# A graph layer with pre-normalisation: node means spread by two DMAs and a ScalarE copy in place of TensorE transposes

## The chip, the core and the metric

The kernel runs on one core of a Trainium2 chip. Five engines work side by side, each on its own list of instructions: PE (TensorE, matrix products; its weight loads are shown apart as PEld), DVE (VectorE), ACT (ScalarE), POOL (GpSimd) and SP (SyncE, which here only issues DMAs). They wait for each other by semaphores. SBUF is the working memory with 128 partitions, PSUM the memory into which TensorE writes, DRAM the memory outside. The metric is the time on the device in microseconds (us), lower is better.

## What is computed

The reference, cut to what matters (50000 nodes of 512 features, 12500 edges, all float32):

```python
def _layernorm(x, axis=-1, eps=1e-05):
    m = jnp.mean(x, axis=axis, keepdims=True)
    v = jnp.var(x, axis=axis, keepdims=True)
    return (x - m) / jnp.sqrt(v + eps)

def layer(h, w, src, dst):
    summed = jax.ops.segment_sum(h[src], dst, num_segments=h.shape[0])
    deg = jax.ops.segment_sum(jnp.ones_like(dst, dtype=h.dtype), dst, num_segments=h.shape[0])
    neighbor_mean = summed / jnp.maximum(deg, 1.0)[:, None]
    message = jnp.concatenate([h, neighbor_mean], axis=-1)
    return jax.nn.relu(jnp.einsum('of,nf->no', w, message))

h = jnp.maximum(_layernorm(x, axis=-1), 0.0)
out = x + layer(h, w, src, dst)
```

## The kernel before

The kernel has an **edge stage** and a **node stage**. The edge stage takes 98 tiles of 128 edges: rows of x are gathered, normalised, turned by TensorE (L1245), summed over runs of equal targets by scans on VectorE (L1032), multiplied by the neighbour half of the weights in 12 products of 512 columns per tile (L1209, L1210, L1212: each float32 value is split into a high and a low part, and three of the four partial products are made), and stored in DRAM.

The node stage takes 391 tiles of 128 nodes (the last has 80) in **groups** of U = 3 tiles: 130 whole groups and one of a single tile. Per group SP loads x twice, once with nodes on the partitions (`xn`, six buffers, which share a tensor that the profile calls d_all) and once turned, with features on the partitions (`x_turned`, three buffers). Since relu((x - m) / s) is relu(x - m) / s, the product is made from relu(x - m), and the standard deviation comes in at the end. The steps of a group g, with their lines:

- **Statistics.** DVE takes `bn_stats` of two of the three tiles (L885) and `bn_aggr` (L894), ACT the sums of the third (L609, L611, L613, L616: "the moments"). Mean and variance go into `n_mv`, one node per partition. ACT takes the square root (L629).
- **Chain.** Six small VectorE instructions of three columns, each of which waits for the one before it (L905, L918, L921, L923, L925, L927), then L937, make scale factors out of the variance. Two of the intermediate values lie in PSUM (`n_root`, `n_std`), the others in `n_small` in SBUF.
- **Means.** In `x_turned` the nodes lie along the columns, so their means are needed as a row on every partition. TensorE does it: three transposes (L1230) of a mean column broadcast over 128 columns into the PSUM tensor `ps_m`.
- **Centre** (DVE, L950): `ps_c` = `x_turned` - `ps_m`, 1536 columns. **High part** (ACT, L644): `h_hi` = relu(`ps_c`). **Low part** (DVE, L961): `h_lo`.
- **Products** (PE): 12 of 512 columns per tile, 36 per group.
- **End of a tile**: DVE adds the gathered edge row (L1144, `a_out`), ACT takes the relu (L736), POOL adds x (L556) and gathers the rows for a later tile (L545). SP stores a group when its three tiles are added (L375).

Every engine's order is written out by hand in functions `node_step(it, k)` and `node_group(it, s)`; nothing is scheduled. A body has 18 tiles (six groups); the first body is written out, then a loop repeats it, then the rest is written out again. The steps of one group are spread over several positions. On each engine at the positions of group g (k // U = g): PE makes the means of group g + 1 and then the products of g. DVE centres g + 1 at the first tile, makes the low part of g + 1 at the second, aggregates g + 2 and runs the chain of g + 1 at the third. ACT takes moments of g + 2, then the high part of g + 1 at the first tile and the root of g + 2 at the third. The end of tile k - 1 stands at position k on DVE, ACT and POOL. SP, at group s, loads x of group s + 5 once the store of s - 1 has landed, stores s, and loads `x_turned` of s + 4.

The first six tiles of the node stage ("the lead", k < 2 * U) have an order of their own, since POOL can gather only after all edge rows have landed:

```python
LATE_PARTS = {U: (0,), U + 1: (1, 2), U + 2: (3, 4)}
# ACT, node_step
if lead and k < U:
    n_stash(k)
elif lead:
    for done in LATE_PARTS[k]:
        n_relu_step(0, done)
```

The statistics of groups 0 and 1 are taken in the last tiles of the edge stage (`e_left(it, k)` is the number of edge tiles that are left).

Of the kernel before, what the change touches and what calls it, by code (L numbers as in the profile page):

```python
# [5 lines left out]
F32 = mybir.dt.float32  # L6
# [10 lines left out]
def build(nc, x, xt, src, dst, wt, out):  # L17
# [30 lines left out]
    ssrc_dram = nc.dram_tensor("sorted_src", [EP, 1], I32, kind="Internal").ap()  # L48

# [5 lines left out]
    with ctx:  # L55
# [62 lines left out]
        n_mv = sb("n_mv", [P, 3, U, 2])  # L118
# [28 lines left out]
        n_root, n_std = ps_a[1][:, 0:U], ps_a[1][:, U:2 * U]  # L147
# [64 lines left out]
        xt_loaded = [sem(f"xt_loaded{k}") for k in range(3)]  # L212
        n_means = sem("n_means")
# [76 lines left out]
        def _(sp):  # L290
# [45 lines left out]

            def store_edges(it, k):
# [9 lines left out]
                if isinstance(it, int) and it >= EAHEAD:  # L347

                    s = it - EAHEAD
                    if k == 0 and s < XR - 1:  # L350
                        load_group(0, s)
                    elif k == EB // 2 and s < 3:
                        load_turned(0, s)

# [4 lines left out]
            def node_group(it, s):  # L359

                b, ks = later((it, s), XR, XR - 1)
# [13 lines left out]
                sp.dma_start(out_grid[:, bass.ds(t0, U), :], xn[:, s, :, :]).then_inc(n_stored[s], 16)  # L375
                if g_inside(it, s + 4):
# [12 lines left out]
        def _(pool):  # L389
# [192 lines left out]
            loop(pool, NT, NB, node_step, 2 * U + 2)  # L582
# [4 lines left out]
        def _(act):  # L587
# [12 lines left out]
            def n_moments(it, g):  # L600
# [4 lines left out]
                place, mv = xn[:, g, U - 1, :], n_mv[:, g % 3, U - 1, :]  # L605
# [12 lines left out]
            def n_sqrt(it, g):  # L618
# [8 lines left out]
                if rows == P:  # L627
                    act.wait_ge(n_moment, (it * XR + g) * 4 + 4)
                nc.scalar.activation(n_small[0:rows, g % 3, 0, 0:u], n_mv[0:rows, g % 3, 0:u, 1], ACT.Sqrt,  # L629
                                     bias=eps[0:rows, 0:1]).then_inc(n_sd, 1)  # L630

# [73 lines left out]
            def edge_step(it, k):  # L705
# [11 lines left out]
                if left == 7:  # L717
                    n_moments(0, 0)
                elif left == 5:
                    n_sqrt(0, 0)  # L720
                elif left == 4:
                    n_moments(0, 1)
                elif left == 3:
                    n_high(0, 0)
                elif left == 2:
                    n_sqrt(0, 1)

            loop(act, TE, EB, edge_step, EB + 1)
# [15 lines left out]
            def node_step(it, k):  # L744
# [15 lines left out]
            loop(act, NT, NB, node_step, 2 * U + 2)  # L760
# [4 lines left out]
        def _(dve):  # L765
# [121 lines left out]
            def n_aggr_step(it, g):  # L887
# [5 lines left out]
                for v in range(U - 1 if rows == P else 1):  # L893
                    last = nc.vector.bn_aggr(n_mv[0:rows, g % 3, v, :], n_bn[0:rows, g % 3, v, :])  # L894
# [12 lines left out]
            def n_chain_step(it, g):  # L907
# [5 lines left out]
                vr, q, c, r = (n_small[0:rows, g % 3, m, 0:u] for m in range(1, 5))  # L913
                var, root, std = n_mv[0:rows, g % 3, 0:u, 1], n_root[0:rows, 0:u], n_std[0:rows, 0:u]
# [171 lines left out]
            def edge_step(it, k):  # L1086
# [21 lines left out]
                if 3 <= left <= 2 * U + 2:  # L1108
                    n_stats_step(0, 2 * U + 2 - left)
                if left == U + 3:  # L1110
                    dve.wait_ge(n_stats, 2)
                    n_aggr_step(0, 0)
                elif left == 4:
                    n_center(0, 0)
                elif left == 3:
                    dve.wait_ge(n_stats, 4)
                    n_aggr_step(0, 1)
                    n_low(0, 0)

            loop(dve, TE, EB, edge_step, EB + 1)  # L1120
# [30 lines left out]
            def node_step(it, k):  # L1151

                if k % U == U - 1:
                    stats = it * (XR * 2) + (k // U + 3) * 2
                    dve.wait_ge(n_stats, min(stats, 2 * NG - 1) if isinstance(it, int) else stats)
                    n_root_step(it, k // U + 1)
                    n_aggr_step(it, k // U + 2)
# [11 lines left out]
                n_stats_step(it, k + 2 * U)  # L1169
# [9 lines left out]
            loop(dve, NT, NB, node_step, 2 * U + 2)  # L1179
# [4 lines left out]
        def _(pe):  # L1184
# [30 lines left out]
            def n_mean_rows(it, g):  # L1215

                if not g_inside(it, g):
                    return
                first = is_first(it) and g == 0
                it, g = later((it, g), XR, 0)  # L1220
                u, rows = g_shape(it, g)

                pe.wait_ge(n_aggr, it * XR + g + 1)
# [90 lines left out]
```

## Time and profile before

| | us |
|---|---|
| median of three runs | 1515.05 (1514.88 to 1515.81) |
| the profiled execution, its own time | 1516.99 |
| its span from first to last instruction | 1515.2 |
| PE busy | 1471.0 |
| DVE busy | 1346.0 |
| POOL busy | 1165.6 |
| ACT busy | 911.4 |

An execution is a little longer than the span of its instructions. The edge stage ends at about 348 us of the span, the node stage takes the rest. Busy time says only how full an engine is; the chain of waits says which work set the end, and the timeline of one group says how much room there is on each engine.

### The profile page before, as it was taken

How to read it: one execution, taken by the hardware profiler on the slowest of the kernel's cores; microseconds unless marked ns; L12 is line 12 of the kernel's file. 1: busy time of each engine (PE TensorE's matmuls, PEld its weight loads, DVE VectorE, ACT ScalarE, POOL GpSimd, SP SyncE). 2: the span in 40 equal slices, each digit the busy share in tenths (PEclk: the TensorE clock that was granted, in tenths of full speed). 3: DMA queues.
4: the chain of work that ended last, by engine and by line, in shares of the span. 5: the costliest groups of instructions: out<-in, count | busy, mean ns of one | idle time of the engine just before them, and what ended most of it. 6: DMA issues, size and time to landing. Idle time of an engine off the chain costs nothing.

```text
span 1515.2 us, 29351 instructions
## 1 busy us (share of the span) xinstructions
PE 1471.0 (97%) x6660; PEld 1170.8 (77%) x6660; DVE 1346.0 (89%) x3199; ACT 911.4 (60%) x1789; POOL 1165.6 (77%) x1220
## 2 busy tenths in 40 slices
PE   4999999999999999999999999999999999999997
PEld 3788888877777777777777777777777777777775
DVE  6999999998988888888888888888888888888885
ACT  3666666665566566656655665666566566656663
POOL 5777777744887888788878878887888788788886
PEclk9999999999999999999999999999999999999999
DMA  6676769854887887787788878777887887788773
GB/s 164 178 186 187 184 185 264 247 144 162 291 296 276 287 296 280 285 292 288 271 290 296 285 277 294 288 277 285 293 289 274 293 290 287 269 298 291 281 273 128
DMA packets 116511, 390.96 MB, mean 258 GB/s; under 512 B 34848, under 2 KB 35268, under 8 KB 116232
## 3 DMA queue, kind: packets, MB, share of 16 engines
q1 hardware_dynamic: 74056, 341.59, 63.1%
q0 software_dynamic: 42432, 49.12, 13.1%
q8 instruction: 8, 0.13, 0.0%
q14 instruction: 15, 0.12, 0.0%
HBM read 341.71 MB, written 128.39 MB: 310 GB/s over the span
## 4 chain that ended last, share of the span: by engine, by line
issue 29%; PE 23%; ACT 22%; DVE 21%; DVEq 3%; DMA 1%; ACTq 0%; POOL 0%; POOLq 0%; SPq 0%
ACT h_hi L644 11%; DVE a_out L1144 6%; PE ps_a L1209 6%; PE ps_a L1210 6%; ACT n_turn L609 6%; PE ps_a L1212 6%; PE ps_h L1245 2%; ACT n_turn L613 2%; DVE n_small L923 2%; ACT n_sum L611 2%; DVE ps_a L927 2%; DVE ps_a L905 1%; DVE n_small L921 1%; DVE n_small L925 1%; DVE n_small L937 1%
## 5 line engine op out<-in xcount | busy, mean ns | idle before, releaser
L556 POOL TENSOR_TENSOR d_all<-d_all,a_out 128x512 f32<-128x512 f32 x391 | 505.4, 1293 | 156.7 <-ACT a_out L736 139.6
L736 ACT ACTIVATE a_out<-a_out,n_small 128x512 f32<-128x512 f32 x391 | 281.6, 720 | 439.5 <-DVE a_out L1144 439.5
L545 POOL DMA_INDIRECT xe<-edge_rows,node_idx x391 | 400.2, 1023 | 69.2 <-issue 34.3
L1209 PE MATMUL ps_h<-w_hi,h_hi 128*128 128x512 f32 x1044 | 423.4, 406 | 0.0
L1210 PE MATMUL ps_h<-w_lo,h_hi 128*128 128x512 f32 x1044 | 412.1, 395 | 0.0
L961 DVE SCALAR_TENSOR_TENSOR h_lo<-ps_c,h_hi 128x1536 fp32r<-128x1536 f32 x131 | 229.0, 1748 | 69.6 <-ACT h_hi L644 69.6
L1212 PE MATMUL ps_h<-w_hi,h_lo 128*128 128x512 f32 x1044 | 285.9, 395 | 0.0
L1212 PEld LDWEIGHTS ps_h<-w_hi,h_lo 128*128 128x128 f32 x1044 | 195.8, 188 | 48.2
L950 DVE TENSOR_TENSOR ps_c<-x_turned,ps_m 128x1536 f32<-128x1536 f32 x131 | 228.7, 1746 | 2.3 <-PE ps_m L1230 1.5
L1210 PEld LDWEIGHTS ps_h<-w_lo,h_hi 128*128 128x128 f32 x1044 | 196.4, 188 | 42.1
L1209 PEld LDWEIGHTS ps_h<-w_hi,h_hi 128*128 128x128 f32 x1044 | 196.1, 188 | 41.2
L1209 PE MATMUL ps_a<-w_hi,h_hi 128*128 128x512 f32 x520 | 206.1, 396 | 2.2 <-DVE a_out L1144 2.2
L1210 PE MATMUL ps_a<-w_lo,h_hi 128*128 128x512 f32 x520 | 205.8, 396 | 0.0
L1144 DVE SCALAR_TENSOR_TENSOR a_out<-xe,n_small,ps_h 128x512 f32<-128x512 f32 x259 | 187.6, 724 | 7.1 <-PE ps_h L1212 5.1
L644 ACT ACTIVATE h_hi<-ps_c 128x1536 fp32r<-128x1536 f32 x131 | 187.4, 1431 | 0.9 <-DVE ps_c L950 0.9
L885 DVE BATCH_NORM_STATS2 n_bn<-d_all 128x6 f32<-128x512 f32 (+1 forms) x261 | 179.5, 688 | 0.0
L1209 PE MATMUL ps_a<-w_hi,op_hi 128*128 128x512 f32 x392 | 163.8, 418 | 2.3 <-DVE op_lo L1044 2.3
L1032 DVE TENSOR_TENSOR_SCAN agg<-goes_on,agg,ps_h 128x128 f32<-128x128 f32 x388 | 164.2, 465 | 1.2
L1210 PE MATMUL ps_a<-w_lo,op_hi 128*128 128x512 f32 x392 | 155.8, 397 | 0.0
L1212 PE MATMUL ps_a<-w_hi,h_lo 128*128 128x512 f32 x520 | 143.2, 397 | 0.0
L681 ACT ACTIVATE op_hi<-agg 128x512 fp32r<-128x512 f32 x98 | 62.0, 633 | 119.7 <-DVE agg L1032 119.7
L460 POOL DMA_INDIRECT xe<-x,edge_idx x92 | 97.7, 1062 | 40.8 <-issue 39.2
(106 smaller groups left out, 1997.1 us busy)
## 6 DMA issues: line engine op xcount, KB each, us to landing
d_all<-x SPq DMA_DIRECT2D x130, 768.0 KB, 4.5
x_turned<-xt SPq DMA_DIRECT2D x130, 768.0 KB
out<-d_all SPq DMA_DIRECT2D x130, 768.0 KB, 3.7
edge_rows<-a_out SPq DMA_DIRECT2D x98, 256.0 KB
xe<-edge_rows,node_idx POOLq DMA_INDIRECT x391, 2.8
d_all<-sorted_dst SPq DMA_DIRECT2D x16, 384.0 KB, 5.2
w_rows<-wt SPq DMA_DIRECT2D x2, 1024.0 KB, 7.3
xe<-x,edge_idx POOLq DMA_INDIRECT x92, 5.1
```

The costliest lines, as they stand in the source:

```text
L545: pool.indirect_dma_start(gathered[0:rows, r, :], None, a_dram, bass.IndirectOffsetOnAxis(node_idx[0:rows, (k // U) % 3, k % U:k % U + 1], 0),
L556: nc.gpsimd.tensor_tensor(place, place, y[0:rows, n_place(k), :], ALU.add).then_inc(n_added, 1)
L644: nc.scalar.activation(h_hi[:, g % 2, :, 0:u * rows], ps_c[:, :, 0:u * rows], ACT.Relu).then_inc(n_hi, 1)
L736: nc.scalar.activation(y[0:rows, n_place(k), :], y[0:rows, n_place(k), :], ACT.Relu, scale=n_small[0:rows, (k // U) % 3, 4, k % U:k % U + ...
L885: nc.vector.bn_stats(n_bn[0:rows, g % 3, u, :], xn[0:rows, g, u, :]).then_inc(n_stats, 1)
L950: nc.vector.tensor_tensor(ps_c[:, :, 0:u * rows], x_turned[:, g % 3, :, 0:u * rows], means, ALU.subtract).then_inc(n_centered, 1)
L961: nc.vector.scalar_tensor_tensor(out=h_lo[:, g % 2, :, 0:u * rows], in0=ps_c[:, :, 0:u * rows], scalar=0.0, in1=h_hi[:, g % 2, :, 0:u * ro ...
L1032: scanned = nc.vector.tensor_tensor_scan(agg[:, k % 3, c, :], goes_on[:, k % 2, :], ps_h[k % 2][:, c * P:(c + 1) * P], 0.0 if first else a ...
L1144: nc.vector.scalar_tensor_tensor(out=y[0:rows, n_place(k), :], in0=gathered[0:rows, k % 6, :], scalar=n_small[0:rows, (k // U) % 3, 5, k % ...
L1209: nc.tensor.matmul(ps[0:rows, :], hi[:, c, 0:rows], w_hi[:, w0 + c, :], start=(c == 0), stop=False)
L1210: nc.tensor.matmul(ps[0:rows, :], hi[:, c, 0:rows], w_lo[:, w0 + c, :], start=False, stop=False)
L1212: last = nc.tensor.matmul(ps[0:rows, :], lo[:, c, 0:rows], w_hi[:, w0 + c, :], start=False, stop=(c == FC - 1))
```

## The change

The means no longer pass through TensorE. SP writes the three mean columns of a group to DRAM (`keep_means`), and, when that has landed, reads them back with a broadcast onto all 128 partitions (`spread_means`), into a part of `w_rows`, which is free once the weights are split. ACT copies them from there into `ps_m` (`n_mean_copy`), from the order (node, tile) into (tile, node). To leave time for that, every statistics step moves one group earlier, so those of three groups are taken in the edge stage, and `n_mv` has six buffers in place of three. One value of the chain (`q`) moves from SBUF into PSUM. The first and last pieces of the ACT and DVE edge loops that are written out grow.

```diff
-        n_mv = sb("n_mv", [P, 3, U, 2])
+        n_mv = sb("n_mv", [P, XR, 2, U])
+        n_means_all = w_rows[:, 0:3, 0:GW]
...
-        n_root, n_std = ps_a[1][:, 0:U], ps_a[1][:, U:2 * U]
+        n_root, n_std, n_q = (ps_a[1][:, m * U:(m + 1) * U] for m in range(3))
...
+            def keep_means(it, g):
...
+                sp.wait_ge(n_sd, it * XR + g + 1)
+                sp.dma_start(means_dram[g % 3, 0:rows * u].rearrange("(p u) -> p u", u=u),
+                             n_mv[0:rows, g, 0, 0:u]).then_inc(means_kept, 16)
...
+            def spread_means(it, g):
...
+                sp.wait_ge(means_kept, (it * XR + g) * 16 + 16)
+                sp.dma_start(n_means_all[:, g % 3, 0:rows * u],
+                             means_dram[g % 3, 0:rows * u].partition_broadcast(P)).then_inc(means_spread[g % 3], 16)
...
             def node_group(it, s):
 
+                keep_means(it, s + 3)
                 b, ks = later((it, s), XR, XR - 1)
...
                 sp.dma_start(out_grid[:, bass.ds(t0, U), :], xn[:, s, :, :]).then_inc(n_stored[s], 16)
+                spread_means(it, s + 3)
                 if g_inside(it, s + 4):
...
+            def n_mean_copy(it, g):
...
+                act.wait_ge(means_spread[g % 3], (it * 2 + g // 3) * 16 + 16)
+                if not first:
+
+                    act.wait_ge(n_centered, it * XR + g)
+                nc.scalar.activation(ps_m[:, 0:u * rows].rearrange("p (u n) -> p u n", u=u),
+                                     n_means_all[:, g % 3, 0:u * rows].rearrange("p (n u) -> p u n", u=u),
+                                     ACT.Copy).then_inc(n_means, 1)
...
-                if left == 7:
-                    n_moments(0, 0)
-                elif left == 5:
-                    n_sqrt(0, 0)
-                elif left == 4:
-                    n_moments(0, 1)
+                if left in (14, 11, 8):
+                    n_moments(0, (14 - left) // 3)
+                elif left in (12, 9, 6):
+                    n_sqrt(0, (12 - left) // 3)
...
                 if k % U == 0:
-                    n_moments(it, k // U + 2)
+                    n_moments(it, k // U + 3)
                     n_high(it, k // U + 1)
                 if k % U == U - 1:
-                    n_sqrt(it, k // U + 2)
+                    n_sqrt(it, k // U + 3)
+                    n_mean_copy(it, k // U + 2)
...
-                if 3 <= left <= 2 * U + 2:
-                    n_stats_step(0, 2 * U + 2 - left)
-                if left == U + 3:
-                    dve.wait_ge(n_stats, 2)
-                    n_aggr_step(0, 0)
-                elif left == 4:
+                if 15 - 3 * U < left <= 15:
+                    n_stats_step(0, 15 - left)
+                if left in (13, 10, 7):
+                    g = (13 - left) // 3
+                    dve.wait_ge(n_stats, 2 * g + 2)
+                    n_aggr_step(0, g)
+                if left == 4:
                     n_center(0, 0)
...
-                n_stats_step(it, k + 2 * U)
+                n_stats_step(it, k + 3 * U)
...
             def node_step(it, k):
-                if k % U == 0:
-                    n_mean_rows(it, k // U + 1)
                 rows, g, u = n_rows(it, k), k // U, k % U
```

On SP, inside the loop of the node stage, one group reads before (`d_all<-x` is the load of x, `out<-d_all` the store):

```order
L326 DMA d_all<-x 128x1536
L374 REGISTER_ALU
L375 ISA
L375 DMA out<-d_all 128x1536
L334 ISA
L334 DMA x_turned<-xt 128x1536
```

and in the change:

```order
L350 DMA means_of_group<-n_mv 128x3
L331 ISA
L331 DMA d_all<-x 128x1536
L407 REGISTER_ALU
L408 ISA
L408 DMA out<-d_all 128x1536
L360 ISA
L361 DMA w_rows<-means_of_group 128x384
L339 ISA
L339 DMA x_turned<-xt 128x1536
```

The small store now stands ahead of the load of x, and the broadcast behind the store of the group, on the one queue.

On ACT, in the lead, from the root of group 3 to the first relus, it reads before (`he<-ps_a` is the stash of tile 2, `n_turn` and `n_sum` the moments, `a_out<-a_out,n_small` a relu):

```order
L629 ACTIVATE n_small<-n_mv,eps 128x3
L742 ACTIVATE he<-ps_a 128x512
L609 ACTIVATE n_turn,n_mv<-d_all 128x512
L611 ACTIVATE n_sum<-n_mv 128x1
L613 ACTIVATE n_turn,n_sum<-d_all,n_sum 128x512
L616 ACTIVATE n_mv<-n_sum 128x1
L644 ACTIVATE h_hi<-ps_c 128x1536
L736 ACTIVATE a_out<-a_out,n_small 128x512 x3
L629 ACTIVATE n_small<-n_mv,eps 128x3
L736 ACTIVATE a_out<-a_out,n_small 128x512 x3
```

and in the change:

```order
L663 ACTIVATE n_small<-n_mv,eps 128x3
L678 ACTIVATE ps_m<-w_rows 128x384
L792 ACTIVATE he<-ps_a 128x512
L643 ACTIVATE n_turn,n_mv<-d_all 128x512
L645 ACTIVATE n_sum<-n_mv 128x1
L647 ACTIVATE n_turn,n_sum<-d_all,n_sum 128x512
L650 ACTIVATE n_mv<-n_sum 128x1
L694 ACTIVATE h_hi<-ps_c 128x1536
L786 ACTIVATE a_out<-a_out,n_small 128x512 x3
L663 ACTIVATE n_small<-n_mv,eps 128x3
L678 ACTIVATE ps_m<-w_rows 128x384
L786 ACTIVATE a_out<-a_out,n_small 128x512 x3
```

The copy of the means of group 3 (the second `ps_m<-w_rows`) now stands between the relu of tile 2 and those of tiles 3, 4 and 5.

## Rows read from the trace of the kernel before

**Rows 1.** The page: busy time (share, instructions), and the chain by engine.
```profile
PE 1471.0 (97%) x6660; PEld 1170.8 (77%) x6660; DVE 1346.0 (89%) x3199; ACT 911.4 (60%) x1789; POOL 1165.6 (77%) x1220
...
issue 29%; PE 23%; ACT 22%; DVE 21%; DVEq 3%; DMA 1%; ACTq 0%; POOL 0%; POOLq 0%; SPq 0%
```
**Rows 2.** Chain in order of time, one group: start us, length us, what.
```profile
904.46 0.05 ACT a_out L736
...
907.03 1.44 ACT h_hi L644
...
912.41 0.76 DVE a_out L1144
913.20 0.04 ACT a_out L736
```
**Rows 3.** Timeline of PE, same group: start us, length us, instruction.
```profile
910.72 0.50 PE L1230 MATMUL ps_m<-ident,n_mv 128*128 128x128 f32 x3
...
910.98 0.48 PE L1209 MATMUL ps_h<-w_hi,h_hi 128*128 128x512 f32 x1
...
911.30 0.39 PE L1210 MATMUL ps_h<-w_lo,h_hi 128*128 128x512 f32 x1
...
911.53 0.39 PE L1209 MATMUL ps_h<-w_hi,h_hi 128*128 128x512 f32 x1
```
**Rows 4.** Timeline of ACT and DVE, same group; in brackets idle before, and releaser.
```profile
911.76 0.28 ACT L629 ACTIVATE n_small<-n_mv,eps 128x3 f32<-128x3 f32 x1
...
913.08 1.76 DVE L950 TENSOR_TENSOR ps_c<-x_turned,ps_m 128x1536 f32<-128x1536 f32 x1
...
913.20 0.73 ACT L736 ACTIVATE a_out<-a_out,n_small 128x512 f32<-128x512 f32 x1 [1.15 <-DVE a_out L1144]
```
**Rows 5.** Timeline of POOL and SP's queue, same group.
```profile
905.93 1.30 POOL L556 TENSOR_TENSOR d_all<-d_all,a_out 128x512 f32<-128x512 f32 x1
...
907.39 0.36 SPq L375 DMA_DIRECT2D out<-d_all  x1
...
911.24 0.35 SPq L326 DMA_DIRECT2D d_all<-x  x1
```
**Rows 6.** DMA issues: count, KB each, median us from issue to landing.
```profile
d_all<-sorted_dst SPq DMA_DIRECT2D x16, 384.0 KB, 5.2
```
**Rows 7.** Landing of the node stores, L375, from 500 to 1450 us.
```profile
DMA to landing us min/median/max: 3.6/3.7/4.1
```
**Rows 8.** Windows: one stretch of the node stage, last columns clock, DMA share, GB/s.
```profile
600.00:1400.00 800.00, 792.69 (x3523) 628.25 (x3522) 703.66 (x1451) 489.13 (x992) 645.35 (x633) 1.00 0.80 286
```
**Rows 9.** Groups of DVE from 520 to 1480 us: busy us, mean ns, idle before.
```profile
L923 DVE TENSOR_SCALAR n_small<-n_small 128x3 f32<-128x3 f32 x109 | 21.0, 193 | 3.8
L927 DVE RECIPROCAL ps_a<-n_small 128x3 f32<-128x3 f32 x109 | 20.1, 184 | 3.8
...
L921 DVE TENSOR_TENSOR n_small<-n_small,ps_a 128x3 f32<-128x3 f32 x109 | 17.3, 159 | 3.8
```
**Rows 10.** The same from 100 to 470 us, the edge stage's form of L923.
```profile
L869 DVE TENSOR_SCALAR e_small<-e_small 128x2 f32<-128x2 f32 x36 | 5.5, 153 | 0.0
```
**Rows 11.** Timeline of the lead: ACT, DVE, POOL and SP's queue.
```profile
365.28 0.28 ACT L629 ACTIVATE n_small<-n_mv,eps 128x3 f32<-128x3 f32 x1
...
376.12 1.44 ACT L644 ACTIVATE h_hi<-ps_c 128x1536 fp32r<-128x1536 f32 x1
```
**Rows 12.** The same lead on DVE.
```profile
368.33 3.82 DVE L923 TENSOR_SCALAR n_small<-n_small 128x3 f32<-128x3 f32 x1
```
**Rows 13.** The same lead on POOL and SP's queue.
```profile
368.34 3.78 POOL L556 TENSOR_TENSOR d_all<-d_all,a_out 128x512 f32<-128x512 f32 x3
...
369.68 0.34 SPq L375 DMA_DIRECT2D out<-d_all  x1
```
**Rows 14.** Timeline of PE in the last edge tiles.
```profile
331.56 0.66 PE L1245 MATMUL ps_h<-ident,he 128*128 128x128 f32 x4 [0.66 <-ACT he L667]
```
**Rows 15.** Timeline of PE at the last group.
```profile
1495.05 0.23 PE L1230 MATMUL ps_m<-ident,n_mv 80*128 80x80 f32 x1
```

More of the change, by code:

```diff
@@ L212, in build @@
         xt_loaded = [sem(f"xt_loaded{k}") for k in range(3)]
+        means_kept = sem("means_kept")
+        means_spread = [sem(f"means_spread{k}") for k in range(3)]
         n_means = sem("n_means")
@@ L353, in store_edges @@
                         load_turned(0, s)
+                    n = it * EB + k - (TE - 12)
+                    if 0 <= n and n % 3 == 0 and n < 3 * U:
+                        keep_means(0, n // 3)
+                    elif 0 <= n and n % 3 == 2 and n < 3 * U:
+                        spread_means(0, n // 3)
             EAHEAD = (TE - 6 * EB - 2) // EB
@@ L628, in n_sqrt @@
                     act.wait_ge(n_moment, (it * XR + g) * 4 + 4)
-                nc.scalar.activation(n_small[0:rows, g % 3, 0, 0:u], n_mv[0:rows, g % 3, 0:u, 1], ACT.Sqrt,
+                nc.scalar.activation(n_small[0:rows, g % 3, 0, 0:u], n_mv[0:rows, g, 1, 0:u], ACT.Sqrt,
                                      bias=eps[0:rows, 0:1]).then_inc(n_sd, 1)
+            def n_mean_copy(it, g):
+                if not g_inside(it, g):
+                    return
+                first = is_first(it) and g == 0
+                it, g = later((it, g), XR, 0)
+                u, rows = g_shape(it, g)
+                act.wait_ge(means_spread[g % 3], (it * 2 + g // 3) * 16 + 16)
[4 more added lines that the diff above has]
+                                     ACT.Copy).then_inc(n_means, 1)
             def n_high(it, g):
@@ L893, in n_aggr_step @@
                 for v in range(U - 1 if rows == P else 1):
-                    last = nc.vector.bn_aggr(n_mv[0:rows, g % 3, v, :], n_bn[0:rows, g % 3, v, :])
+                    last = nc.vector.bn_aggr(n_mv[0:rows, g, :, v], n_bn[0:rows, g % 3, v, :])
                 last.then_inc(n_aggr, 1)
@@ L912, in n_chain_step @@
                 u, rows = g_shape(it, g)
-                vr, q, c, r = (n_small[0:rows, g % 3, m, 0:u] for m in range(1, 5))
-                var, root, std = n_mv[0:rows, g % 3, 0:u, 1], n_root[0:rows, 0:u], n_std[0:rows, 0:u]
+                vr, c, r = (n_small[0:rows, g % 3, m, 0:u] for m in (1, 3, 4))
+                var, root, std, q = n_mv[0:rows, g, 1, 0:u], n_root[0:rows, 0:u], n_std[0:rows, 0:u], n_q[0:rows, 0:u]
                 base = (it * XR + g) * CHAIN
@@ L1213, in product @@
                 return last
[L1215 to L1223, printed above, removed]
-                if rows == P:
-                    pe.wait_ge(n_moment, (it * XR + g) * 4 + 4)
-                if not first:
-                    pe.wait_ge(n_centered, it * XR + g)
-                for v in range(u):
-                    last = nc.tensor.transpose(ps_m[:, v * P:v * P + rows], n_mv[0:rows, g % 3, v, 0:1].to_broadcast([rows, P]),
-                                               ident[0:rows, 0:rows])
-                last.then_inc(n_means, 1)
             def e_turn(it, k):
```

35 lines of the change are left out of this document (21 added, 14 removed).

## The prediction

> **What bounds the kernel now.** The page comes first. PE is busy 97% of the span, but the chain that ended last gives PE only 23%, ACT 22%, DVE 21% and "issue" 29% [rows 1]. A busy PE need not be the bound, so the next view is the chain in order of time, over one group of the node stage. The reader is to see that it never enters PE there: relu of ACT at 904.46, `h_hi` on ACT at 907.03, the last L1144 of the group on DVE at 912.41, the same relu at 913.20 [rows 2]. That is a ring of 8.74 us: L1144, relu (L736), the moments, `h_hi`, then on DVE `h_lo`, an L1144, the chain of small steps, and L1144 again.
>
> PE runs at nearly the same pace, and must be told apart. Its products start 0.23 us apart; the three transposes at 910.72 are followed by a product at 910.98 and the next not before 911.30 [rows 3]. From 910.72 to 911.30 is 0.58, where one product alone would take 0.23, so the transposes cost 0.58 - 0.23 = 0.35 us, say 0.34. PE needs 36 x 0.233 + 0.34 = 8.73 us per group, the ring 8.74. Both are full. Which one yields decides this case: with the ring in charge, taking 0.34 us from PE makes PE wait, no more.
>
> The room beside the ring: after the root at 911.76 ACT stands idle 1.15 us until the relu at 913.20, and DVE wants `ps_m` at 913.08 [rows 4].
>
> **The change, part by part.** I take 129 groups, and put the sum against the profiled execution (1516.99, span 1515.2); the three runs' median is 1.94 lower, and the difference carries over.
>
> *Transposes gone from PE, inside the loop:* 0.34 us x 129 = 44 us less work, at nothing gained, since the ring covers it. 0 us.
>
> *The copy on ACT, inside the loop.* Nothing of this shape is in the trace. Between the three-column root (0.28, [rows 4]) and the 1536 columns of `h_hi` (1.44, [rows 2]) a straight line gives 0.28 + 1.16 x 381 / 1533 = 0.57 us for 384 columns; the ends are 0.28 and 1.44. It falls into the 1.15 us of idle time [rows 4], which covers it; at 1.44 it would not, by 0.3 us a group, and that would be as rival B. Queued behind it on ACT is the relu of the group's last tile, which is on the ring. If the copy ends after 913.16, the ring grows.
>
> *When the broadcast lands.* The statistics of three groups ahead give `keep_means` its data at the root, about 912.0, far ahead of need. The broadcast is issued behind the store of the group, on the same queue, at 907.4, and is wanted by the copy one group of ACT's order later, at 912.04. Before, the load of x waits for that store and goes at 911.24, so the store takes 3.85 us with its wait [rows 5]; over the stage it lands after 3.6 to 4.1 [rows 7]. What the broadcast (192 KB, 128 pieces) adds is not in the trace. The nearest row is the broadcast of 384 KB in the edge stage, 5.2 us in all [rows 6]. Lower end: nothing, it lands with the store, 3.85. Upper end: wholly behind it, 3.85 + 5.2 = 9.05. A store of 768 KB takes 3.85 us in all, so 192 KB at the same pace are 0.25 x 3.85 = 0.96, and I take 4.8 us; it is nearest to the store's row, as the queue is the same.
>
> The ring that this makes: relu at 904.46, add of POOL from 905.93 to 907.23, store at 907.39 [rows 2, 5], landing L later, copy 0.6 with its wait, next relu. Its length is 2.93 + L + 0.6. It stays below 8.74 as long as L is below 5.2. With L = 4.8 it is 8.3: covered, 0 us. Past 5.2, a relu that is late by d lengthens the ring by d, and takes d from the wait of POOL's add, so d = (L - 5.2) / 2.
>
> *The small store* stands ahead of the load of x on SP, which goes about 1.2 us later (root at 911.76 plus 0.28 plus one issue, against 911.24 [rows 4, 5]). Groups of x are loaded five ahead and now needed three ahead, so a group of slack remains: 0 us. Its cost to the DMA engines is 128 pieces of 12 bytes; with the broadcast they must fit into the 20% that is free [rows 8].
>
> By the Trainium skill (DMA: Bandwidth & Descriptors, Anatomy of one DMA) a DMA takes about 2.0 us and its bytes at 436 GB/s. As an estimate from that page the store and the broadcast behind it, 983 KB, land after 4.3 us, and the ring would be 7.8; the same page has transfers below 512 bytes slow at DRAM, which speaks against `keep_means`. By either, the loop doesn't wait.
>
> *The temporary in PSUM.* L923 has a mean of 193 ns, its like in the edge stage, two columns in SBUF, 153 [rows 9, 10]. With its input in PSUM I expect some 165. L921, 159 now, writes PSUM; the row of the kind that writes PSUM from SBUF is L927 with 184 [rows 9], and I expect 178. Sum 343 in place of 352: -0.009 x 129 = -1 us. Ends: 153 + 159 gives -5.2, 193 + 184 gives +3.2.
>
> In the Trainium skill (VectorE: DVE Perf Modes, The TRN2 errata) an operand in PSUM has a fixed cost of 120 cycles where SBUF has 58. By that page, as an estimate, L923 would take 65 ns more and the stage 8 us. L921 reads a PSUM operand already and takes 159 ns, which is against it [rows 9].
>
> *The lead.* Once, L923 took 3.82 us, over exactly the 3.78 us in which POOL made three adds [rows 12, 13]. Out of SBUF, it should not wait for POOL, and 3.1 us of the lead would go (the next L1144 then waits for the first of the adds). But a new wait comes. The means of group 3 are spread behind the store of group 0, which waits for POOL's third add and was issued at 369.68 [rows 13]. On ACT their copy stands right after the root at 365.28 [rows 11], with the relus of tiles 3, 4 and 5 queued behind it, and the moments and `h_hi` of group 3 behind those. By my count the third add comes 0.5 us earlier than before (less of PE and of the wait for means, but a start that is 0.5 us later, below), the store at 369.2. Landing 369.2 + 4.8 = 374.0; copy to 374.6; three relus, some 0.65 apart, to 376.5; moments 1.93 (904.46 to 907.03 in [rows 2], less one relu of 0.64) to 378.5. So `h_hi` starts at 378.5 in place of 376.12 [rows 11]: **+2.4 us**. PE has nothing to do meanwhile, which costs nothing further, as the ring is what is late. Ends: L = 3.85 gives +1.4, L = 9.05 gives +6.6.
>
> *The edge stage.* Three groups of statistics in place of two, and all of them at tiles where DVE is still full. DVE work of 6 `bn_stats` in place of 4, and the moments on ACT three times in place of twice. Before, PE lost 0.66 us to a late `he` behind such moments [rows 14]. With three sets at tiles where DVE has no slack I expect it twice more, +1.3, against two sets of transposes less before the first node product, -0.7: about +0.5, already counted in the lead. Ends -1 and +3.
>
> *The end.* There the loop is written out, DVE is quicker, and PE was the bound: the last transposes run at 1495.05 without any idle time [rows 15]. Three groups at -0.34: -1.0 us. Ends 0 and -2.7 (eight groups).
>
> Sum: +2.4 - 1 - 1 = +0.4. Profiled 1517.4; median of the runs **1515.5**.
>
> **The rivals.**
> *A: PE is the bound after all.* If the DVE-ACT ring only keeps step with PE, the period falls to 8.40: -0.34 x 129 = -44, 1471. For it: PE 97% and 8.73 against 8.74. Against: the chain of waits stays on ACT and DVE for the whole group [rows 2], and PE has 23% of it in the span [rows 1], most of that outside the loop. Chance 0.04.
> *B: the broadcast lands late in every group*, and the copy takes the relu with it; it ends on the slow side. It decides from L = 5.2. The DMA engines are busy 80% already [rows 8], and 384 KB of broadcast took longer than 768 KB of store [rows 6, 7]. L = 5.5 gives d = 0.15, 129 x 0.15 = +19, 1534; L = 6 gives +52, 1567. Chance 0.20.
> *C: the small terms fall well.* L923 and L921 at their lower ends (-5.2), the lead at +1.4, the end at -1 or -2: 1509 to 1511. Chance 0.14.
> *D: the small terms fall badly.* PSUM at +3.2, lead and edge at +4 and more: 1521. Chance 0.07.
> *The move doesn't take place* where the ring is in charge: then PE's 44 us turn into waits; that is the forecast itself.
>
> **How the numbers follow.** The forecast's case has 0.55. Within 0.2% (3.0 us, about what a measurement of this kernel can tell from no change) lies most of it, 0.43, with 0.06 on either side. A and C are faster (0.18), but for 0.02 of C; B and D slower (0.27), but for 0.02. Faster 0.06 + 0.16 = 0.22; slower 0.06 + 0.25 = 0.31; same 0.47. The range reaches from C's low end, 1509, to B's L = 5.5, 1536; A and the far half of B are left out, some 0.15.
>
> **What would show it.** In the loop: period still 8.74 in the chain, through ACT and DVE; PE with about 0.3 us idle per group before its first product, where the transposes were, waiting for `h_lo`. The copy at 0.5 to 0.6 us, its waits on the broadcast small. In the lead: a wait of ACT of some 8 us for the broadcast of group 3, and L923 nowhere above 0.3 us. A copy that waits in every group, with a period of 8.9, would be B; a period near 8.4 would be A. The sum is also wrong if DVE's order holds a wait on PE that the profile puts down to issue.

## The result and the profile after

| | before | after |
|---|---|---|
| median of the runs, us | 1515.3 | 1658.79 (1651.93 to 1665.3) |
| ratio, 95% interval | | 1.0943 (1.0925 to 1.0962) |
| span of the profiled execution, us | 1515.2 | 1655.1 |

The forecast was 1515.5 with a range from 1509 to 1536. The change costs 143 us. The page of the profile comes first: DMAs, which had 1% of the chain that ended last [rows 1], now have 38%.

```profile
PE 1479.1 (89%) x6269; PEld 1156.2 (70%) x6269; DVE 1348.6 (81%) x3199; ACT 992.5 (60%) x1920; POOL 1159.2 (70%) x1220
...
DMA 38%; PE 18%; issue 16%; POOL 11%; ACT 9%; DVE 5%; SPq 1%; POOLq 1%; ACTq 0%; DVEq 0%
DMA w_rows<-means_of_group 28%; DMA means_of_group<-n_mv 9%; POOL d_all L590 6%; PE ps_a L1259 5%; PE ps_a L1260 5%; PE ps_a L1262 5%; POOL xe L579 5%; ACT a_out L786 3%; ACT h_hi L694 3%; PE ps_h L1276 2%; DVE a_out L1194 1%; ACT n_turn L643 1%; DVE agg L1083 1%; SPq L408 1%; ACT n_turn L647 1%
```

The waits of the whole span say who is held up: ACT's copy (L678) by the broadcast, the centring (L1001) by the copy, PE by the low part (us in total, times, longest).

```profile
ACT ps_m L678 <- DMA w_rows<-means_of_group: 229.4, 127, 10.4
...
DVE ps_c L1001 <- ACT ps_m L678: 172.8, 112, 6.3
PE ps_h L1259 <- DVE h_lo L1012: 143.0, 99, 8.9
```

The timelines of one group show it at work (in brackets idle before, and releaser). It is one of the slow groups: its broadcast goes out 1.46 us behind the store, where the median is 0.5, and its store and the next are 10.95 us apart, where the mean is 9.98. First ACT:

```profile
1010.18 0.28 ACT L663 ACTIVATE n_small<-n_mv,eps 128x3 f32<-128x3 f32 x1
1013.86 0.69 ACT L678 ACTIVATE ps_m<-w_rows 128x384 f32<-128x384 f32 x1 [3.41 <-DMA w_rows<-means_of_group]
1014.49 0.71 ACT L786 ACTIVATE a_out<-a_out,n_small 128x512 f32<-128x512 f32 x1
```

The same group on DVE:

```profile
1011.39 0.75 DVE L1194 SCALAR_TENSOR_TENSOR a_out<-xe,n_small,ps_a 128x512 f32<-128x512 f32 x1 [0.70 <-DVE n_small L988]
1014.70 1.76 DVE L1001 TENSOR_TENSOR ps_c<-x_turned,ps_m 128x1536 f32<-128x1536 f32 x1 [2.56 <-ACT ps_m L678]
```

And on SP's queue:

```profile
1005.65 0.36 SPq L408 DMA_DIRECT2D out<-d_all  x1
1007.11 0.34 SPq L361 DMA_DIRECT2D w_rows<-means_of_group  x1
...
1016.60 0.36 SPq L408 DMA_DIRECT2D out<-d_all  x1
```

The copy starts after 3.41 us of idle time and takes the relu with it: what the relu reads was ready at 1012.14, and the relu starts at 1014.49. The store follows the relu, and the next broadcast the store. Landing of L361 between 500 and 1450 us, from its own issue:

```profile
DMA to landing us min/median/max: 5.0/6.2/7.8
```

The window from 600 to 1400 us, columns as in [rows 8]:

```profile
600.00:1400.00 800.00, 708.89 (x2885) 549.10 (x2884) 629.72 (x1282) 485.05 (x962) 569.70 (x561) 0.97 0.89 274
```

The DMA engines are busier than before (0.89 against 0.80) and move less (274 against 286 GB/s, [rows 8]). The mean clock granted to TensorE is 0.97 of full speed here against 1.00 before; PE is not the bound in either, and now it is busy only 708.89 us of the 800. The profile page's DMA rows, as far as they matter (before, x landed after 4.5 us and the store after 3.7):

```profile
d_all<-x SPq DMA_DIRECT2D x130, 768.0 KB, 6.3
x_turned<-xt SPq DMA_DIRECT2D x130, 768.0 KB, 7.6
out<-d_all SPq DMA_DIRECT2D x130, 768.0 KB, 4.4
...
means_of_group<-n_mv SPq DMA_DIRECT2D x130, 1.5 KB, 4.9
```

So there are two suspects: a new ring (relu, add, store, broadcast, copy, relu), and DMAs that all became slower. The pace is told below by the mean distance of the group stores that start between 500 and 1450 us: the first and the last of 107 in the kernel before stand at 508.49 and 1447.86, 8.86 us apart in the mean; after, 95 from 509.55 to 1447.24, 9.98. Over 130 groups the difference of 1.12 is the whole 143 us.

### The profile page after: what moved, and what is told of

Same layout as the page of the kernel before. It is cut to its first block, busy times and chain, and to the rows that moved or that the text cites. A ratio compares the mean times of both kernels' runs of the same rounds, so it can differ in the third digit from the quotient of the medians.

```text
span 1655.1 us, 28993 instructions
## 1 busy us (share of the span) xinstructions
PE 1479.1 (89%) x6269; PEld 1156.2 (70%) x6269; DVE 1348.6 (81%) x3199; ACT 992.5 (60%) x1920; POOL 1159.2 (70%) x1220
## 4 chain that ended last, share of the span: by engine, by line
DMA 38%; PE 18%; issue 16%; POOL 11%; ACT 9%; DVE 5%; SPq 1%; POOLq 1%; ACTq 0%; DVEq 0%
DMA w_rows<-means_of_group 28%; DMA means_of_group<-n_mv 9%; POOL d_all L590 6%; PE ps_a L1259 5%; PE ps_a L1260 5%; PE ps_a L1262 5%; POOL xe L579 5%; ACT a_out L786 3%; ACT h_hi L694 3%; PE ps_h L1276 2%; DVE a_out L1194 1%; ACT n_turn L643 1%; DVE agg L1083 1%; SPq L408 1%; ACT n_turn L647 1%
## 5 line engine op out<-in xcount | busy, mean ns | idle before, releaser
L1259 PE MATMUL ps_h<-w_hi,h_hi 128*128 128x512 f32 x1044 | 436.5, 418 | 144.2 <-DVE h_lo L1012 143.0
L1260 PE MATMUL ps_h<-w_lo,h_hi 128*128 128x512 f32 x1044 | 426.2, 408 | 0.0
L1001 DVE TENSOR_TENSOR ps_c<-x_turned,ps_m 128x1536 f32<-128x1536 f32 x131 | 229.6, 1753 | 173.5 <-ACT ps_m L678 172.8
L1259 PEld LDWEIGHTS ps_h<-w_hi,h_hi 128*128 128x128 f32 x1044 | 203.0, 194 | 236.3 <-issue 176.2
L1262 PE MATMUL ps_h<-w_hi,h_lo 128*128 128x512 f32 x1044 | 294.6, 405 | 0.0
L1262 PEld LDWEIGHTS ps_h<-w_hi,h_lo 128*128 128x128 f32 x1044 | 203.6, 195 | 50.8
L1260 PEld LDWEIGHTS ps_h<-w_lo,h_hi 128*128 128x128 f32 x1044 | 203.7, 195 | 45.4
L678 ACT ACTIVATE ps_m<-w_rows 128x384 f32<-128x384 f32 x131 | 90.4, 690 | 229.5 <-DMA w_rows<-means_of_group 229.4
```

Source lines behind the costliest of these rows:

```text
L1001: nc.vector.tensor_tensor(ps_c[:, :, 0:u * rows], x_turned[:, g % 3, :, 0:u * rows], means, ALU.subtract).then_inc(n_centered, 1)
L1259: nc.tensor.matmul(ps[0:rows, :], hi[:, c, 0:rows], w_hi[:, w0 + c, :], start=(c == 0), stop=False)
L1260: nc.tensor.matmul(ps[0:rows, :], hi[:, c, 0:rows], w_lo[:, w0 + c, :], start=False, stop=False)
L1262: last = nc.tensor.matmul(ps[0:rows, :], lo[:, c, 0:rows], w_hi[:, w0 + c, :], start=False, stop=(c == FC - 1))
```

## The experiments

In this order: each part of the change alone or undone, each DMA alone, the ring, the pieces of the small store, and what more the kernel has in it. The kernel before took 1515.5 to 1516.1 in the same jobs.

**Temporary in PSUM alone** (in the kernel before).

```diff
-        n_root, n_std = ps_a[1][:, 0:U], ps_a[1][:, U:2 * U]
+        n_root, n_std, n_q = (ps_a[1][:, m * U:(m + 1) * U] for m in range(3))
```


> The kernel before with the temporary of the chain in PSUM and nothing else. I expect L923's like at about 165 ns, its one stall of 3.8 us in the lead gone, and 1515.3 - 3 - 1 = 1511 us. If a PSUM operand costs 65 ns more: 1520 us.

Measured 1510.7 (1509.84 to 1512.13), ratio 0.9965 (0.9951 to 0.9978). Groups of DVE from 520 to 1480 us:

```profile
L921 DVE TENSOR_TENSOR ps_a<-n_small,ps_a 128x3 f32<-128x3 f32 x108 | 18.0, 167 | 3.7
L923 DVE TENSOR_SCALAR n_small<-ps_a 128x3 f32<-128x3 f32 x108 | 17.4, 161 | 3.7
```

Against [rows 9] L921 has 8 ns more and L923 32 less: 0.024 x 129 = 3.1 us less. The single L923 of 3.82 us [rows 12] takes 0.16 now.

**Both DMAs left out**, the copy kept, no transposes.

```diff
-                keep_means(it, s + 3)
...
-                spread_means(it, s + 3)
...
-                act.wait_ge(means_spread[g % 3], (it * 2 + g // 3) * 16 + 16)
```


> Both small DMAs are left out; ACT still copies 384 columns of the same shape into PSUM, but from what lies in w_rows, so the centre step subtracts something that is not the means. TensorE makes no means. This is what the change would give with a broadcast that costs nothing. If the DVE-ACT ring is the bound, as I argued: 1508 to 1515 us, period 8.7. If TensorE was the bound (rival A): about 1471 us, period 8.4.

Measured 1511.35 (1510.6 to 1512.12), ratio 0.997 (0.9959 to 0.9981). The 44 us of transposes that PE lost bring nothing against the 1510.7 of the run before: the ring of ACT and DVE was the bound. The copy (668 ns in the mean), the statistics three groups ahead and the new edge loop cost nothing either. This is the floor for what follows.

**TensorE makes the means, both DMAs run beside it**, unused; SP waits for each small store and before it for the old broadcast.

```diff
+                for v in range(u):
+                    last = nc.tensor.transpose(ps_m[:, v * P:v * P + rows], n_mv[0:rows, g, 0, v:v + 1].to_broadcast([rows, P]),
+                                               ident[0:rows, 0:rows])
```


> TensorE makes the means again, by transposes, and ACT copies nothing; the two small DMAs of each group still run, on their places in the order of SP's queue, but no engine waits for the broadcast (SP waits for the small store ahead of the broadcast, and for an old broadcast ahead of the small store). Statistics three groups ahead and the temporary in PSUM stay. Theory 1: 1510 to 1530 us. Theory 2 (load on the DMA engines): over 1580 us.

Measured 1577.68 (1574.66 to 1580.19), ratio 1.0413 (1.0397 to 1.0429). Without anyone in the computation who waits for them, the DMAs cost over 60 us: the first suspect can't be alone. The chain has 57% on the store of the group:

```profile
DMA out<-d_all 57%; PE ps_a L1255 5%; PE ps_a L1256 5%; PE ps_a L1258 5%; SPq L331 3%; PE ps_h L1291 2%; POOL d_all L592 2%; POOL xe L581 2%; DMA d_all<-x 2%; DMA xe<-edge_rows,node_idx 1%; DVE agg L1079 1%; DVE e_bn L1019 1%; DVE a_out L1190 0%; ACT h_hi L690 0%; SPq L410 0%
```

**The broadcast ahead of the store** of the group, behind the load.

```diff
                 load_group(b, ks)
+                spread_means(it, s + 3)
...
-                spread_means(it, s + 3)
```


> The broadcast of group s + 3 is issued ahead of the store of group s, behind the load of x, and so no longer waits for the adds. Theory 1 (the ring relu, add, store, broadcast, copy, relu is what costs 143 us): the copy's waits nearly vanish and the period falls back to the DVE-ACT ring, 8.75 us, 1510 to 1535 us in all. Theory 2 (the DMA engines cannot carry the added packets, whatever waits for them): still above 1600 us.

Measured 1688.03 (1685.47 to 1694.33): worse. Waits of the whole span on SP's queue:

```profile
SPq L331 <- DMA out<-d_all: 426.5, 124, 5.3
SPq L361 <- DMA means_of_group<-n_mv: 365.4, 126, 4.6
```

SP now stands before the broadcast until the small store, issued just before, has landed, and the store of the group stands behind both. The ring is not broken, it runs through the small store: in the chain the small store has 25% and the broadcast 16%.

**Each DMA alone**, with a copy that waits for nothing and reads columns of `w_rows` that lie still.

```diff
+        other_rows = w_rows[:, 4:7, 0:GW]
...
-                act.wait_ge(means_spread[g % 3], (it * 2 + g // 3) * 16 + 16)
```


> The changed kernel with the broadcast DMA left out and the ScalarE copy fed from columns of the weights that lie still in SBUF, so the centring subtracts values that are not the means. Only the small store (128 pieces of 12 bytes per group) is left of the two DMAs, and no engine waits for it. Theory T2 (the DMA engines lose time to the added packets, the small store among them): 1540 to 1575 us, as the small store is half of the added packets, with the landings of x, x_turned and the gathers well above the 4.5 us of before. Theory T3 (a load of its own matters little; the time goes where SP waits for the small store before the broadcast, and where ScalarE waits for the broadcast): 1511 to 1516, as the kernel without both DMAs had 1511.

> The changed kernel with the small store left out; the broadcast reads 384 numbers of one row of x (the same 1536 bytes for all 128 partitions) at its old place in SP's queue, waits for no small store, and no engine waits for it: the copy reads other columns of SBUF, so the centring subtracts values that are not the means. T2 (load): 1540 to 1575. T3 (queue and wait): 1511 to 1516. In both, the broadcast's own landing tells whether it is slow by itself: at 5.5 us or more it is slow without the small store beside it.

> As the kernel with the broadcast alone, but the 128 partitions read 128 different rows of x, 1536 bytes each: same bytes, same number of pieces, no piece read twice. The centring again subtracts values that are not the means. If reading one place 128 times is what makes the broadcast slow, it lands here after some 4 us and the time is 1511 to 1516; if the number and size of the pieces is what counts, landing and time are those of the kernel with the broadcast alone, within 0.5 us and 4 us.

> The changed kernel with all its DMAs and all of SP's waits; only the copy on ScalarE waits for nothing, and reads columns of SBUF that lie still, so the centring subtracts values that are not the means. T1 (the ring relu, add, store, broadcast, copy, relu is the whole cost): 1511 to 1516. T2 and T3 (load, or SP's wait for the small store): 1560 to 1580, as the kernel in which TensorE made the means and both DMAs ran had 1578; what is left from there to 1659 is then the ring's.

Measured: small store alone 1546.22 (1541.53 to 1546.76); broadcast of one row alone 1515.59 (1513.57 to 1519.71); 128 different rows 1513.09 (1511.74 to 1517.33); both, copy free, 1575.84 (1572.63 to 1580.21). So 192 KB more per group cost 2 to 4 us, and 1.5 KB in pieces of 12 bytes cost 35 alone and 60 beside the broadcast (which there reads the bytes just written, and alone a row of x). The profile page's DMA rows with the small store alone:

```profile
q1 hardware_dynamic: 92872, 341.80, 71.2%
...
d_all<-x SPq DMA_DIRECT2D x130, 768.0 KB, 6.9
x_turned<-xt SPq DMA_DIRECT2D x130, 768.0 KB, 10.0
out<-d_all SPq DMA_DIRECT2D x130, 768.0 KB, 8.3
```

The group's store lands after 8.3 us where it was 3.7 [rows 7]. Since the next load waits for it, the queue settles in another rhythm. Timeline of SP's queue, same kernel:

```profile
1002.64 0.36 SPq L332 DMA_DIRECT2D d_all<-x  x1
1003.18 0.36 SPq L407 DMA_DIRECT2D out<-d_all  x1
1003.73 0.34 SPq L340 DMA_DIRECT2D x_turned<-xt  x1
1007.44 0.33 SPq L351 DMA_DIRECT2D means_of_group<-n_mv  x1
1011.81 0.36 SPq L332 DMA_DIRECT2D d_all<-x  x1
```

All three transfers of 768 KB go out within 1.1 us, where before the load went some 3.8 us behind the store [rows 5]. From 500 to 1450 us the store stands less than 1 us behind the load in 91 of 103 groups. The broadcast of one row landed after 5.8 us, that of 128 rows after 3.9, same bytes and pieces.

**Place or pieces** of the small store, and **the ring without it** (the copy waits again).

```diff
-                sp.dma_start(means_dram[g % 3, 0:rows * u].rearrange("(p u) -> p u", u=u),
-                             n_mv[0:rows, g, 0, 0:u]).then_inc(means_kept, 16)
+                sp.dma_start(means_dram[g % 3, 0:u].rearrange("(p u) -> p u", u=u),
+                             n_mv[0:1, g, 0, 0:u]).then_inc(means_kept, 16)
```


> The kernel with the small store alone, but of the 128 pieces only one is written (partition 0, 12 bytes); SP's order and its wait for the root ahead of the load of x are the same. The copy reads columns of SBUF that lie still, so the centring subtracts values that are not the means. Theory T4 (the cost of the small store is its place: SP waits for the root, the load of x goes out later and runs into the group's store): about 1546, as with 128 pieces, with the store of the group landing after some 8 us. Theory T5 (the cost is the 128 pieces themselves): 1511 to 1516, and the store lands after 3.7 to 4.3 us.

> The kernel with the small store alone, all 128 pieces, but issued behind the load of x and not ahead of it, so the load doesn't wait for the root. The centring again subtracts values that are not the means. T4 (place): 1511 to 1516. T5 (the pieces): about 1546.

> The kernel with the broadcast alone (it reads one row of x 128 times, no small store exists, the values are not the means), but the ScalarE copy waits for it, as in the changed kernel. The same without that wait had 1515.6. Theory T1 (ring relu, add, store, broadcast, copy, relu, longer by (L - 5.2) / 2 per group, L from the issue of the store to the landing of the broadcast): the broadcast landed 5.8 us after its issue, 0.4 to 0.8 behind the store's, so L is 6.2 to 6.6, 129 x 0.5 to 0.7 is 65 to 90 us, and the time 1575 to 1605. If the wait is hidden after all, 1515 to 1520, and the rest of the changed kernel's time is from the small store.

> As the kernel before this one, but the DMA that the copy waits for reads 128 different rows of x and not one row 128 times (values that are not the means). Without the wait it landed after 3.9 us. T1: L is 4.3 to 4.7, under the 5.2 at which the ring starts to count, so 1511 to 1518. A time near that of the kernel before this one would say that 5.2 is wrong, or that the landing grows once it is waited for.

Measured: one piece 1511.29 (1510.49 to 1511.63), so SP's wait for the root costs nothing. All pieces behind the load: 1614.87 (1611.67 to 1621.99), which is not the 1546 that either theory named; the place decides how dear the pieces are, and this one is worse. Why it is worse stays open. Ring with the broadcast of one row: 1576.86 (1576.3 to 1581.23), 61 us above the same without the wait. Ring with 128 different rows: 1525.04 (1524.24 to 1527.44), 12 above the same without the wait, and 7 above the range that was expected. The two broadcasts are issued 0.42 us behind the store in every group. Landing from its own issue, one row:

```profile
DMA to landing us min/median/max: 5.2/5.6/6.9
```

And 128 rows:

```profile
DMA to landing us min/median/max: 3.8/3.9/6.0
```

With L = 0.42 + 5.6 = 6.0 the prediction's (L - 5.2) / 2 gives 0.41 x 129 = 53 us, with L = 4.3 nothing. Measured are 61 and 12. The formula for the ring is within 8 and 12 us of the two. The second shows one source of the rest: there the copy still waited 35 times, for transfers that landed late, the lead's among them:

```profile
ACT ps_m L674 <- DMA w_rows<-x: 35.0, 35, 8.8
```

**What about the pieces.**

```diff
-    means_dram = nc.dram_tensor("means_of_group", [3, GW], F32, kind="Internal").ap()
+    means_dram = nc.dram_tensor("means_of_group", [3, P, F], F32, kind="Internal").ap()
...
-                sp.dma_start(means_dram[g % 3, 0:rows * u].rearrange("(p u) -> p u", u=u),
-                             n_mv[0:rows, g, 0, 0:u]).then_inc(means_kept, 16)
+                sp.dma_start(means_dram[g % 3, 0:rows, 0:U],
+                             n_mv[0:rows, g, 0, 0:U]).then_inc(means_kept, 16)
```


> The kernel with the small store alone, ahead of the load of x, 128 pieces of 12 bytes, but each piece goes to a row of its own, 2048 bytes from the next. The copy reads columns of SBUF that lie still, so the centring subtracts values that are not the means. If the cost of the small store (1546 against 1511) comes from pieces that meet in the same 1536 bytes: 1511 to 1516, and the store of a group lands after 3.7 to 4.3 us. If it comes from pieces this small, wherever they go: about 1546.

> As the kernel before this one, but the 128 pieces are 512 bytes each (64 KB, other data) and lie side by side. If small pieces are what costs: 1511 to 1516. If 128 further writes cost by their number: about 1546. The Trainium skill (DMA: Bandwidth & Descriptors) puts the bound for slow transfers at 512 bytes, and by it this kernel is in the clear and the two with 12 bytes are not.

> The changed kernel with both DMAs and all of SP's waits, but the pieces of the small store go to rows of their own (2048 bytes apart), the broadcast reads a row of x, and the ScalarE copy waits for nothing and reads columns that lie still (so the centring subtracts values that are not the means). Beside it stands the same with all pieces in one row, 1575.8. If the meeting of the pieces in 1536 bytes is the whole cost of the small store: 1514 to 1518, as the broadcast alone. If the mere number of pieces costs once the broadcast's are there too: 1530 to 1576.

> The changed kernel with nothing else changed but that the pieces of the small store go to rows of their own and the broadcast reads a row of x (values that are not the means); the copy waits for the broadcast, and SP waits for the small store before it issues the broadcast. If the pieces that meet are the whole rest: 1575 to 1580, as the ring without the small store (1576.9). If SP's wait for the small store has a part of its own: 1585 to 1625. If neither: near 1659.

Measured: apart 1510.86 (1509.77 to 1511.9), wide 1511.85 (1510.49 to 1512.9), apart with the broadcast, copy free, 1516.05 (1514.9 to 1527.57), the same with the copy waiting 1572.78 (1570.8 to 1574.34). The same 128 pieces of 12 bytes are free when each has a row of its own. The profile page of the kernel with pieces apart:

```profile
q1 hardware_dynamic: 92872, 341.80, 67.8%
...
d_all<-x SPq DMA_DIRECT2D x130, 768.0 KB, 4.8
...
out<-d_all SPq DMA_DIRECT2D x130, 768.0 KB, 3.9
```

The columns of q1 are packets, MB and share of 16 engines' span. Packets and bytes are those of the small store alone, to the digit; the time that the packets took is 67.8% of 1508.8, 1023 us per engine, against 71.2% of 1544.7, 1100.

The last kernel differs from the change in two things, the place of the pieces and the row that is broadcast (a row of x, and not the bytes that the small store has just written), and takes 86 us less. Its broadcast (L361, 500 to 1450 us) lands after 5.4 where that of the change does after 6.2:

```profile
DMA to landing us min/median/max: 5.0/5.4/5.9
```

No run takes these two things apart once the broadcast is there. Without it the place alone was changed, and brought the whole 35 us (1546.22 against 1510.86).

**The moments moved** behind the relu that follows the high part; with the temporary in PSUM, in the kernel before, and once without transposes and DMAs.

```diff
                 if k % U == 0:
-                    n_moments(it, k // U + 2)
                     n_high(it, k // U + 1)
+                if k % U == 1:
+                    n_moments(it, k // U + 2)
```


> The kernel before, with the temporary in PSUM (1510.7), and ScalarE's moments moved from ahead of the high part to behind the relu that follows it, where ScalarE stands idle 2.07 us and the moments take 1.93. The high part can start 0.9 us earlier. If the ring of VectorE and ScalarE sets the pace and TensorE needs 8.73 us a group with its transposes, the mean period falls from 8.86 towards 8.73: 1495 to 1505. If TensorE is not that close behind or something else takes over: 1509 to 1512.

> The kernel without transposes and without both DMAs (1511.35; the copy reads whatever lies in SBUF, so the centring subtracts values that are not the means), with the same move of ScalarE's moments. TensorE's need falls to 8.39 a group. If the ring was all that held the time, it falls well below 1511: 0.3 to 0.5 us a group, 1450 to 1475. If the ring shrinks by less: 1490 to 1500. This tells what the change could bring if the means came for nothing and the ring were shorter.

Measured 1497.95 (1497.32 to 1498.88), ratio 0.9883 (0.9867 to 0.99), faster than the kernels before and after, and 1457.54 (1457.3 to 1457.86). The stores stand 8.73 and 8.40 us apart (109 and 111 of them), just what PE needs with and without transposes by the prediction's count. The chain of the first:

```profile
PE 93%; DVE 3%; issue 1%; DMA 1%; ACT 1%; POOL 1%; DVEq 0%; POOLq 0%; SPq 0%; ACTq 0%
```

## Why the prediction was wrong

The 143 us by the runs: from 1515.3 to the floor, -4; both DMAs as load, with the small store's pieces apart, +5 (1511.35 to 1516.05); the copy's wait for the broadcast, +57 (to 1572.78); the pieces side by side and the broadcast reading them, +86 (to 1658.79). Only the third step is a single difference. The last step works through the ring as well, as the broadcast lands later in it. Either of two terms would have taken the time out of the range: the wait, with the pieces apart, gives 1572.78, and the small store alone 1546.22.

- **What bounds the kernel** was right: the ring of ACT and DVE, with PE just behind. Taking the transposes away changed nothing (1511.35 against 1510.7), and once the ring was shortened the same step was worth 40 us, of 44 predicted. Over all groups the gap is wider than in the one group that was read (8.74 against 8.73): the mean period was 8.86, since two of the six groups of a body take 9.37 and 8.89. That the two came out within 0.01 us of each other is owed to the group that was picked.
- **The copy**: 0.57 us expected, 0.69 measured (0.67 where it needn't wait). It would fit into its 1.15 us of idle time, if the broadcast were there.
- **The small store at 0 us: the step that failed, by omission.** It was looked at for its place in the queue and for its 128 pieces as a number. The text even wrote that slow small transfers speak against `keep_means`, and still put no price on it. Its place costs nothing there (one piece: 1511.29), nor does the number (apart: 1510.86). What costs is that the pieces share 1536 bytes of DRAM: 35 us alone (1546.22), and up to 86 with the broadcast that reads them and the copy that waits. The text had no rival for it; rival B got the direction but not the size.
- **The landing, L = 4.8: mis-sized.** In the change the broadcast is issued 0.5 us behind the store (median of 95 groups, 1.5 in the worst, where SP stood for the small store) and lands 6.2 later: L = 6.7, the copy starts 6.85 after the store in the mean. It was sized from the store's row, though the row of the same kind, a broadcast, stood beside it with 5.2 us [rows 6], and the bracket of 3.85 to 9.05 held the value. (That row has 16 transfers of the edge stage, and 4.4 us in the changed kernel: it is no sure guide either.) The ring was rightly drawn and rightly forecast to count from 5.2 us on: at 4.3 it cost 12 us, at 6.0 it cost 61.
- **The price of a late landing was too low.** With L = 6.7 the prediction's own formula gives 0.75 x 129 = 97 us; by it the time would have been some 1610. The rest is in the same ring. In the mean of 94 groups of the change it is 6.85 us from the store to the copy, 0.66 to the relu and 2.46 to the next store, together 9.97, the whole period. The formula lets the last part fall by half of the lateness, from 2.93 to 2.18, and it fell to 2.46. The mean period before was 8.86 and not 8.74, so the ring grew by 1.12 and not by 0.75. SP's wait for the small store has little part in it: the broadcast goes out 0.60 behind the store in the mean, and 0.50 in the kernel with the pieces apart. What differs is the landing, 6.2 against 5.4. How much of that is due to the place of the pieces and how much to what the broadcast reads stays open.
- **By the Trainium skill** (DMA: Bandwidth & Descriptors, Anatomy of one DMA) the landing was to be 4.3 us, as an estimate; the trace has 6.7. The formula there is a fit to DMAs that GpSimd issues, and these are issued by SP. The same page of the Trainium skill (Specifications) has transfers below 512 bytes done as a read, a change and a write back, and so below full rate. The runs agree for 512 bytes; pieces of 12 bytes are as cheap when they lie apart. That pieces which are each read and written back get in each other's way when they meet in the same bytes would fit both, but no run looked at that.
- **The temporary**: -1 us in the loop and 3.1 in the lead expected, -3.1 and the stall gone measured. L921 took 167 ns (178 expected), L923 161 (165). By the Trainium skill (VectorE: DVE Perf Modes, The TRN2 errata) L923 was to take 65 ns more; it took 32 less.
- **The lead** came in the order that was written, with the same landing mis-sized: the broadcast of group 3 was there 6.4 us behind the store. Expected: store at 369.2, copy from 374.0, high part at 378.5. Measured: store at 368.78, and on ACT:

```profile
375.20 0.68 ACT L678 ACTIVATE ps_m<-w_rows 128x384 f32<-128x384 f32 x1 [10.43 <-DMA w_rows<-means_of_group]
375.81 1.93 ACT L786 ACTIVATE a_out<-a_out,n_small 128x512 f32<-128x512 f32 x3
...
379.57 1.43 ACT L694 ACTIVATE h_hi<-ps_c 128x1536 fp32r<-128x1536 f32 x1
```
- **Edge stage and end**: +0.5 and -1.0 expected; together with the lead and the copy without their DMAs the runs give +0.6, too small to divide.
- **The range** ended at L = 5.5 inside rival B (the text has 1534 for it in one place and 1536 in another). Its own text had 1567 at L = 6 and a chance of 0.20 for the whole; a rival whose unknown had a bracket three times as wide as its margin deserved more.

## What to carry to other kernels

When a result leaves through a store and a later step waits for what is queued behind that store, write down the ring through memory, with the landing of a transfer of the same kind (here a broadcast, not the larger store), and its slack; here 5.2 us stood against a landing of 6.7. Before a value per partition is written to DRAM, ask where the pieces fall: side by side in 1536 bytes 128 of them per group cost 35 us by themselves, and in rows of their own nothing. And relieve the ring before the engine that runs beside it: moving 1.93 us of ScalarE's work into idle time brought 13 us, and only then is the 40 us of the transposes to be had.

## What the runs showed of the hardware

- 128 writes of 12 bytes side by side in 1536 bytes of DRAM slow other transfers on the same queue: the store of 768 KB landed after 8.3 us (3.9 with the pieces 2048 bytes apart), the load after 6.9 (4.8).
- Reading one row of 1536 bytes 128 times landed after 5.8 us, 128 different rows after 3.9. Off the path the difference is 2.5 us of the total, hardly more than the runs scatter; on it, it is 52.
- A load that waits for a store's landing on one queue can settle in a slower rhythm (with the small store alone, 9.14 us a group against 8.86): three transfers bunched within 1.1 us, then a gap, where they were spread before. Whether it can leave that rhythm by itself no run shows.
